# A row-recurrent convolution on one core: chain 0 leads by three rows, and GpSimd copies and normalises first chunks

**Profiler page.** How to read it: one execution, slowest core, us unless ns; L and a number is a source line. 1 busy time by engine, 2 the same in 40 slices (tenths; PEclk the granted TensorE clock), 3 DMA queues, 4 the chain that set the end, 5 groups by cost and what they waited for, 6 DMA issues and landing times.

```text
span 2031.5 us, 28137 instructions
## 1 busy us (share of the span) xinstructions
PE 1955.1 (96%) x8806; PEld 1658.8 (82%) x8806; DVE 1789.2 (88%) x3444; ACT 1600.6 (79%) x2910; POOL 554.9 (27%) x301
## 2 busy tenths in 40 slices
PE   1599999999999999999999999999999999999998
PEld 0478888888888888888888888888888888888887
DVE  5888888889988888989998888988998888888887
ACT  6789999998988879987798889888656665666553
POOL 1022222222222222222222222222222222222223
PEclk6799999999999999999999999999999999999999
DMA  9946655666556545665466655566223423342322
GB/s 392 371 137 209 200 195 171 196 213 235 171 182 212 177 138 176 215 195 176 162 209 194 195 164 163 184 194 222 100 98 130 162 98 112 130 148 98 122 98 74
DMA packets 220627, 356.30 MB, mean 175 GB/s; under 512 B 8384, under 2 KB 203968, under 8 KB 220480
## 3 DMA queue, kind: packets, MB, share of 16 engines
q1 hardware_dynamic: 220480, 354.51, 53.2%
HBM read 236.52 MB, written 117.96 MB: 174 GB/s over the span
## 4 chain that ended last, share of the span: by engine, by line
PE 94%; DMA 2%; DVE 2%; ACT 2%; issue 1%; SPq 0%; POOLq 0%; POOL 0%; DVEq 0%; ACTq 0%
PE y_ps L423 56%; PE one_ps L423 19%; PE minus_ps L423 19%; DMA xr<-in_x 2%; DVE bn L710 1%; ACT unused L587 1%; ACT xn L539 1%; ACT unused L596 0%; DVE z L813 0%; DVE e L823 0%; ACT positive L567 0%; SPq L304 0%; DVE xn L891 0%; DVE z L825 0%; DVE e L841 0%
## 5 line engine op out<-in xcount | busy, mean ns | idle before, releaser
L413 POOL TENSOR_TENSOR xr<-positive,xr 128x800 f32<-128x800 f32 (+1 forms) x292 | 545.2, 1867 | 1471.6 <-DVE middle L834 1051.8
L423 PE MATMUL y_ps<-ends,w 128*128 128x264 f32 (+3 forms) x3504 | 787.2, 381 | 1.8 <-DVE ends L848 1.8
L539 ACT ACTIVATE xn<-xr,norm 128x102 f32<-128x102 f32 x1520 | 777.3, 586 | 4.4 <-DVE norm L772 4.4
L423 PEld LDWEIGHTS y_ps<-ends,w 128*128 128x128 f32 x3504 | 656.9, 190 | 106.4 <-issue 2.7
L423 PE MATMUL y_ps<-e,w 128*128 128x264 f32 (+3 forms) x1752 | 440.1, 388 | 11.0 <-DVE e L823 6.4
L423 PE MATMUL one_ps<-middle,w 128*128 128x264 f32 (+3 forms) x1752 | 439.3, 387 | 5.1 <-ACT plus_one L551 5.0
L423 PE MATMUL minus_ps<-middle,w 128*128 128x264 f32 (+3 forms) x1752 | 437.5, 386 | 0.0
L423 PEld LDWEIGHTS y_ps<-e,w 128*128 128x128 f32 x1752 | 330.9, 191 | 75.1 <-DVE e L823 10.0
L423 PEld LDWEIGHTS one_ps<-middle,w 128*128 128x128 f32 x1752 | 331.3, 191 | 66.5 <-issue 5.6
L564 ACT ACTIVATE positive<-y_ps 128x272 f32<-128x272 f32 (+1 forms) x292 | 155.6, 533 | 285.2 <-DVE z L813 270.7
L423 PEld LDWEIGHTS minus_ps<-middle,w 128*128 128x128 f32 x1752 | 331.2, 191 | 59.2
(11 more groups left out here) (65 smaller groups left out, 682.5 us busy)
## 6 DMA issues: line engine op xcount, KB each, us to landing
xr<-in_x SPq DMA_DIRECT2D x96, 1200.0 KB, 8.9
out<-xr SPq DMA_DIRECT2D x95, 1200.0 KB, 6.5
stat_in<-in_x SPq DMA_DIRECT2D x116, 900.0 KB, 5.6
xr<-in_x SPq DMA_DIRECT2D x12, 900.0 KB, 12.7
out<-xr SPq DMA_DIRECT2D x3, 400.0 KB, 3.9
xr<-in_taps SPq DMA_DIRECT2D x1, 576.0 KB, 15.0
bias_col<-in_bias SPq DMA_DIRECT2D x1, 0.5 KB, 15.5
```

Of the source, the lines that this page charges most:

```text
L413: nc.gpsimd.tensor_tensor(x_row(c, n, lo, hi), positive[lane][:, lo:hi, :], x_row(c, n, lo, hi), ALU.add).then_inc(row_final[lane], 1)
L423: return nc.tensor.matmul(bank, weight, moving, start=start, stop=stop, skip_group_check=True)
L539: last = nc.scalar.activation(rows_n, rows, ACT.Identity, scale=norm[c][:, g % 2, 0, b:b + 1], bias=norm[c][:, g % 2, 1, b:b + 1])
```

**Starting point.**

| what | us |
|---|---|
| median of 3 runs (2031.27 to 2034.41) | 2032.06 |
| profiled execution, its own time | 2033.2 |
| its span | 2031.5 |
| TensorE busy in the span | 1955.1 |
| VectorE / ScalarE / GpSimd busy | 1789.2 / 1600.6 / 554.9 |
| chain 0's first normalising begins | 53.0 |
| chain 1's last VectorE statistics begin, end | 89.92, 92.07 |
| TensorE's first products of step 3 begin | 115.84 |
| TensorE's last ends products of the last two single rows begin | 2014.72, 2022.41 |

**Reference program.**

```python
def conv_row(row):      # 9 taps along W, 128 -> 128 channels
    return conv_general_dilated(row, w, window_strides=(1,), padding=[(4, 4)], ...)

def step(carry, x_row):
    out = relu(conv_row(x_row + carry) + bias[None, :, None])
    return (out, out)

# x: (64, 128, 36, 100) f32; group norm: 32 groups of 4 channels, per image
xn = group_norm(x, eps=1e-5)
_, outs = lax.scan(step, zeros, rows_of(xn))     # 36 rows, each needs the row before
result = x + outs
```

**Modification.** LEAD goes from 2 to 3. The chunk of the first three rows is no longer loaded by itself: GpSimd copies those rows, for chain 0 two chunks and for chain 1 one, out of the half images that were loaded for the statistics. GpSimd also normalises chain 0's second chunk, which ScalarE did before in step 2. The order of ScalarE's and VectorE's first operations is interleaved anew, half images go to other slots, and the weights are loaded behind nine half images.

```diff
-    LEAD = 2
+    LEAD = 3
...
-        read_from(1, g, H * (g - 1) - 4)
+        read_from(1, g, H * (g - 2) + AGGREGATE + LEAD + 1)
...
-    def norm_part(c, k, at):
-        if c == 0 and k == 1:
-            return (0, G) if at == R - 1 else (0, 0)
+    def norm_part(at):
         return ((0, 3), (3, 6), (6, 8))[at]
...
-        CHUNK_OF_SLOT = {SLOTS: (0, 1), SLOTS + 1: (0, 2), SLOTS + 2: (1, 1)}
+        CHUNK_OF_SLOT = {SLOTS: (0, 2), SLOTS + 1: (1, 1), SLOTS + 2: (1, 2)}
+        WEIGHTS_SLOT = FIRST_SLOTS - 1
+        COPIED = (2, 1)
...
+            def slot_free(slot, behind):
+                if behind:
+                    c, g, j = behind
+                    sp.wait_ge(stat_taken[slot], half_use[behind] + 1)
+                    if g == 0 and j % 2 == 0:
+                        sp.wait_ge(rows_copied, copies_by(c, j // 2))
+                elif slot == WEIGHTS_SLOT:
+                    sp.wait_ge(weights_step, WEIGHT_STEPS)
...
-            for j in range(FIRST_SLOTS):
+            for j in FIRST_ORDER[:WEIGHTS_BEHIND]:
                 load_half(0, 0, j)
...
-            for c in CHAINS:
-                for j in FIRST_ORDER[FIRST_SLOTS if c == 0 else 0:-4]:
-                    load_half(c, 0, j)
-                load(c, 0)
-                for j in FIRST_ORDER[-4:]:
-                    load_half(c, 0, j)
+            for j in FIRST_ORDER[WEIGHTS_BEHIND:]:
+                load_half(0, 0, j)
+            for j in FIRST_ORDER:
+                load_half(1, 0, j)
...
+            def copy_rows(c, b):
+                slot, count = half_slot[c, 0, 2 * b], COPIED[c]
+                pool.wait_ge(stat_loaded[slot], 16 * (half_use[c, 0, 2 * b] + 1))
+                nc.gpsimd.tensor_copy(
+                    xr[c][:, 0:count, b, :],
+                    half_in(slot)[:, 0:count * R * W].rearrange("p (k n) -> p k n", k=count),
+                ).then_inc(rows_copied, 1)
...
+            def normalise_second(b):
+                for rows, rows_n in image_planes(0, 1, b):
+                    last = nc.gpsimd.tensor_scalar(rows_n, rows, norm[0][:, 0, 0, b:b + 1],
+                                                   norm[0][:, 0, 1, b:b + 1], ALU.mult, ALU.add)
+                last.then_inc(second_normalised, 1)
+
+            clear_rows(0)
+            for b in range(G):
+                copy_rows(0, b)
+            clear_rows(1)
+            copy_rows(1, 0)
+            copy_rows(1, 1)
+            pool.wait_ge(stats_step[0], STAT_STEPS)
+            for b in range(G):
+                normalise_second(b)
+                if b == MIDDLE:
+                    copy_rows(1, 2)
...
+            final(0, 0)
+            copy_rows(1, 5)
+            final(1, 0)
...
             row_ends(1)
-            for j in halves_1[4:7]:
+            for lane in LANES:
+                row_begins(lane, 2)
+            take_pieces(1, halves_1[3])
+            take_pieces(1, halves_1[4])
+            row_ends(2)
+            for j in halves_1[5:7]:
                 take_pieces(1, j)
```

More of the change, by code:

```diff
@@ L184, in conv_scan_kernel @@
         rows_cleared = sem("rows_cleared")
+        rows_copied = sem("rows_copied")
         weights_step = sem("weights_step")
@@ L204, in conv_scan_kernel @@
         first_normalised = sem("first_normalised")
+        second_normalised = sem("second_normalised")
         first_norm_ready = sem("first_norm_ready")
@@ L256, in conv_scan_kernel @@
         FIRST_NORM_1 = (0, 4)
-        half_slot, half_use = {}, {}
-        uses = [0] * FIRST_SLOTS
-        CHUNK_OF_SLOT = {SLOTS: (0, 1), SLOTS + 1: (0, 2), SLOTS + 2: (1, 1)}
+        half_slot, half_use, half_behind = {}, {}, {}
+        CHUNK_OF_SLOT = {SLOTS: (0, 2), SLOTS + 1: (1, 1), SLOTS + 2: (1, 2)}
+        WEIGHTS_SLOT = FIRST_SLOTS - 1
+        uses, latest = [0] * FIRST_SLOTS, [None] * FIRST_SLOTS
         def half_in(slot):
@@ L272, in place_half @@
             half_use[c, g, j] = uses[slot]
+            half_behind[c, g, j] = latest[slot]
             uses[slot] += 1
+            latest[slot] = (c, g, j)
         FIRST_ORDER = list(range(2 * G - 4)) + [2 * G - 4, 2 * G - 2, 2 * G - 3, 2 * G - 1]
-        for c in CHAINS:
-            for i, j in enumerate(FIRST_ORDER):
-                place_half(c, 0, j, (2 * G * c + i) % FIRST_SLOTS)
-        first_uses = list(uses)
+        FREE_ORDER = (6, 4, 5, 0, 1, 2, 3)
+        for i, j in enumerate(FIRST_ORDER):
+            place_half(0, 0, j, i % WEIGHTS_SLOT)
+        for i, j in enumerate(FIRST_ORDER):
+            place_half(1, 0, j, FREE_ORDER[i % FIRST_SLOTS])
+        last_first = list(latest)
         for c in CHAINS:
@@ L284, in conv_scan_kernel, with copies_by, loads_of @@
                     place_half(c, g, j, 2 * c + j % 2)
+        COPIED = (2, 1)
+        def copies_by(c, b):
+            return G * c + b + 1
+        def loads_of(c, k):
+            return len(range(k % XS, k + 1, XS)) - (k % XS < COPIED[c])
         def summed(c, g):
@@ L295, in conv_scan_kernel @@
         WEIGHT_STEPS = 6
+        WEIGHTS_BEHIND = 9
         @block.sync
         def _(sp):
+            def slot_free(slot, behind):
[6 more added lines that the diff above has]
+                    sp.wait_ge(weights_step, WEIGHT_STEPS)
             def load_half(c, g, j):
-                slot, use = half_slot[c, g, j], half_use[c, g, j]
+                slot = half_slot[c, g, j]
                 b, half = divmod(j, 2)
-                if use:
-                    sp.wait_ge(stat_taken[slot], use)
+                slot_free(slot, half_behind[c, g, j])
                 sp.dma_start(
@@ L335, in _ @@
             sp.dma_start(bias_col[:, :], bias.rearrange("(c one) -> c one", one=1)).then_inc(weights_loaded, 16)
-            for c in CHAINS:
-                for j in FIRST_ORDER[FIRST_SLOTS if c == 0 else 0:-4]:
-                    load_half(c, 0, j)
-                load(c, 0)
-                for j in FIRST_ORDER[-4:]:
-                    load_half(c, 0, j)
+            for j in FIRST_ORDER[WEIGHTS_BEHIND:]:
+                load_half(0, 0, j)
+            for j in FIRST_ORDER:
+                load_half(1, 0, j)
             for slot in range(SLOTS, FIRST_SLOTS):
                 c, k = CHUNK_OF_SLOT[slot]
-                sp.wait_ge(stat_taken[slot], first_uses[slot])
+                slot_free(slot, last_first[slot])
                 load(c, k)
[L348 to L354, removed]
+            for c in CHAINS:
+                for j in range(2):
+                    load_half(c, 1, j)
             for step in range(STEPS):
@@ L402, in _, with clear_rows @@
                                     channel_multiplier=-1).then_inc(mask_ready, 1)
-            for c in CHAINS:
+            def clear_rows(c):
                 nc.gpsimd.memset(xn[c][:, :, :, :, :], 0.0).then_inc(rows_cleared, 1)
+            def copy_rows(c, b):
[5 more added lines that the diff above has]
+                ).then_inc(rows_copied, 1)
             def final(lane, step):
@@ L414, in final @@
                                         ALU.add).then_inc(row_final[lane], 1)
-            for step in range(STEPS):
+            def normalise_second(b):
[14 more added lines that the diff above has]
+                    copy_rows(1, 2)
+            copy_rows(1, 3)
+            copy_rows(1, 4)
+            final(0, 0)
+            copy_rows(1, 5)
+            final(1, 0)
+            copy_rows(1, 6)
+            copy_rows(1, 7)
+            for step in range(1, STEPS):
                 for lane in LANES:
@@ L531, in normalise @@
                 if first == 0 and (c or k):
-                    act.wait_ge(x_loaded[c][k % XS], 16 * (k // XS + 1))
+                    if loads_of(c, k):
+                        act.wait_ge(x_loaded[c][k % XS], 16 * loads_of(c, k))
+                    else:
+                        act.wait_ge(rows_copied, copies_by(c, G - 1))
                     act.wait_ge(stats_step[c], STAT_STEPS * (g + 1))
@@ L619, in normalised_in @@
                         continue
-                    first, end = norm_part(c, k + 1, at)
+                    first, end = norm_part(at)
                     if step >= ROWS:
@@ L642, in _ @@
                     take_half(0, 2 * b + half)
-            take_half(1, halves_1[0])
+            take_sum(1, 0, halves_1[0])
             roots(0, 0)
-            act.wait_ge(rows_cleared, len(CHAINS))
-            act.wait_ge(x_loaded[0][0], 16)
+            take_square_sum(1, 0, halves_1[0])
+            act.wait_ge(rows_cleared, 1)
+            act.wait_ge(rows_copied, copies_by(0, G - 1))
             act.wait_ge(stats_step[0], STAT_STEPS)
@@ L649, in _ @@
                 normalise(0, 0, first, end).then_inc(first_norm_ready, 1)
+            take_sum(1, 0, halves_1[1])
             act.wait_ge(weights_loaded, 32)
-            take_half(1, halves_1[1])
+            take_one(0, 0)
+            take_square_sum(1, 0, halves_1[1])
+            take_one(1, 0)
             take_half(1, halves_1[2])
```

(42 more changed lines are left out.)

**Forecast.** TensorE, gapless from 115.8 us, was taken as the bound: about 3.5 us gained at start and end, about 12 us lost in nine later gaps, net 8 us slower. Forecast 2040 us, range 2027 to 2047.

**After the run.**

| | before | after |
|---|---|---|
| median us (range, runs) | 2032.24 (2031.27 to 2034.41, 4) | 2045.53 (2045.12 to 2046.08, 4) |
| span of the profiled execution | 2031.5 | 2044.0 |

The account below looks back on a forecast made before the run.

Parts of the forecast that it names:

- Slower, and why: Whole kernel: slower by 8 us net, 2040 us; chance of slower 0.66, within 0.2% 0.17, faster 0.17.
- the second positive part had 0.9 us in hand: ScalarE, every third step: that margin before TensorE wants the bank turns into ending about 1.1 us too late.
- two more images, 2 us: ScalarE, between the positive parts in steps with a third reading: three images normalised instead of one, about 2 us more.
- The sum of the gaps: TensorE, every third step until the first reading pass ends: nine gaps of 1.2 to 1.6 us, about 12 us lost.
- this delay too: Behind the second positive part: the take of one_ps comes 2 us later, so VectorE's ends reach TensorE late too.
- Start and end: Before TensorE is gapless and in the last single rows: about 3.5 us gained in sum.
- a first row about 2 us earlier: Start: chain 0's statistics no longer wait for a chunk load of about 3 us; first row some 2 us earlier.
- chain 1's statistics about 4 us later: Start: VectorE has three rows instead of two ahead of chain 1's last statistics; chain 1 starts some 4 us later.
- 6.7 us of work saved: Start: the third row done ahead of chain 1 saves 6.7 us of work afterwards.
- a normalising wait of about 2 us gone: Start: next row need not wait for ScalarE's normalising of chain 0's second chunk, about 2 us saved.
- 1 us more for a third single row: End: one more row of chain 1 runs alone, taking 7.7 instead of 6.7 us.
- The strongest way to the other side: ScalarE's lateness is absorbed before TensorE needs it, or the start gains more than summed: about 2027 us.

**Why the prediction was right in its mechanism and too small in one term.**

**The main cause.** ScalarE reads each finished row out of TensorE's y_ps banks (its positive part, one for each of the two lanes in a step), and only then can TensorE write the next products into that bank. With a lead of three rows instead of two, the step in which ScalarE fits in a third statistics reading (one pass over a half image) is also a step in which it normalises three images of chain 1, not one, between its two positive parts. The second positive part then frees TensorE's bank too late, and TensorE, which was busy for all of the 380 us from 120 to 500 us before, loses 1.6 to 1.9 us in each of ten steps, about 16.6 us in all. Shown: with nothing but that reading, and the loads ordered by it, moved to the next step the changed kernel took 2029.0 instead of 2045.5 us; and the kernel before, with nothing but the same reading moved into such a step, took 2050.0 instead of 2032.5 us and showed the same ten waits of 10.7 us in sum. With the reading left in place and one of the three images normalised ahead of the first positive part instead, 9.6 of the 16.5 us came back, with the same work for ScalarE in the step; its load in the step as a sum can thus explain 6.9 us at most.

**Slower, and why: right.** The forecast was 2040 us within 2027 to 2047, with two thirds of the chances on slower. Measured: 2045.5 us. It rested on a count of ScalarE's operations between two fixed points: the second positive part had 0.9 us in hand, and two more images, 2 us, would not fit. Four more normalising operations, two for each image, took 1.93 us (2.98 against 1.05), and TensorE waited 1.0 to 1.25 us for the positive part, about the 1.1 us foretold. The Trainium skill (PSUM — Partial Sum Buffer, "Engine vs sequencer instructions") states that ScalarE's queue is strictly first in, first out. The trace agrees: in one of these steps VectorE's operation that the positive part waits for started at 132.13 us and took 1.00 us, but the positive part started only at 135.88 us, when normalising and the reading ahead of it were through.

```profile
132.13 1.00 DVE L883 SCALAR_TENSOR_TENSOR z<-y_ps,xn 128x816 f32<-128x816 f32 x1
...
135.88 0.54 ACT L621 ACTIVATE positive<-y_ps 128x272 f32<-128x272 f32 x1
```

**The sum of the gaps: mis-sized.** The prediction had nine steps of 1.2 to 1.6 us, about 12 us together. There were ten. The tenth, at 554.6 us, belongs to the readings for chain 1's group after the next, which begin before the third reading stops being allowed; the prediction counted the readings for the next group alone. And seven of them cost 1.6 us, the top of the range, three about 1.85 us: the wait for the bank moved TensorE by 1.16 us (1.40 us in the three), the ends products, the last 24 of a step, came another 0.28 us late, and the restart after each of the two pauses took 0.07 us. The ends products wait for VectorE, and VectorE for the operation that ScalarE does right behind its second positive part, reading the bank one_ps; the prediction had foreseen this delay too. About 16.6 instead of about 12 us makes up 4.6 of the 5.5 us by which 2040 fell short; another 0.5 is that 12 - 3.5 = 8.5 us was put at 8. The rest was not traced.

**Start and end: right in the sum.** The prediction had 3.5 us gained, from a first row about 2 us earlier, chain 1's statistics about 4 us later, 6.7 us of work saved, a normalising wait of about 2 us gone, and 1 us more for a third single row. Measured: the first normalising begins 3.3 us earlier (49.7 instead of 53.0 us), VectorE's last statistics of chain 1 end 4.1 us later, TensorE's pause of 1.86 us behind ScalarE's normalising is gone, and the single rows at the end follow each other after 7.69 us. Start and end together gain 3.5 us in the profiles, and the changed kernel with only the third reading moved came out 3.5 us under the kernel before. That the two agree so closely is in part luck: this kernel also keeps three waits of 0.5 us for VectorE at the changes of group, for which the prediction has no term. How the gain divides between the copies, the longer lead and GpSimd's normalising was not tried.

**The strongest way to the other side**, that ScalarE's lateness is absorbed, didn't happen: between positive part and product there is no second buffer, and TensorE had no idle time to give. Absorption takes slack at that one place: with one image moved ahead of the first positive part, ScalarE's own wait of 0.72 us there was used up, and the kernel took 2035.9 us. Nor did the start gain more than was added up: start and end together gained the 3.5 us forecast.

**What to carry to other kernels.**

An engine that is busy 90% of the time (ScalarE: 342 of the 380 us from 120 to 500) can still stop a full one; in the kernel before it was busy for 349.5 of these 380 us, and TensorE did not wait for it once. So count what its fixed order puts between two results that others wait for, not its load per step. When a change shifts the phase of one periodic job (here a chain's normalising by one step in three), look up every other periodic job whose phase was chosen against it (here the third reading) and move it too: that one line made this change faster instead of slower.

**What the runs showed of the hardware that was not expected.**

While GpSimd normalised the second chunk beside them (49.7 to 61.0 us, 0.71 us each on average), two of VectorE's operations with two inputs from SBUF on 128x272 elements (L893, L904) took 0.53 to 0.59 us instead of the 0.44 us of the kernel before, and its eight normalising operations 2.88 instead of 2.61 us. A third operation with two inputs from SBUF (L895) kept its 0.43 us, and operations on the PSUM banks took 0.27 to 0.31 us (0.29 to 0.31 before). From 62.7 to 65.9 us, with GpSimd's normalising over, L893 and L904 took 0.44 us again. That GpSimd was the cause was not tried.

```profile
49.72 2.88 DVE L961 TENSOR_SCALAR xn<-xr,norm 128x102 f32<-128x102 f32 x8
...
53.04 0.59 DVE L893 TENSOR_TENSOR e<-z 128x272 f32<-128x272 f32 x1
53.55 0.43 DVE L895 TENSOR_TENSOR z<-z 128x272 f32<-128x272 f32 x1
54.02 0.53 DVE L904 SCALAR_TENSOR_TENSOR middle<-z 128x272 f32<-128x272 f32 x1
```

TensorE's granted clock after a pause differed between two executions with the same order of TensorE's work. In both it was 1.00 of full speed from 104 to 116 us, with TensorE busy for 9.7 of these 12 us. In the profile of the kernel before, a pause of 1.86 us ended at 115.84 us; in the kernel before with its reading moved, the same pause of 1.86 us ended at 115.78 us. The two stretches behind it: length, then busy time and number of instructions of TensorE, its weight loads, VectorE, ScalarE and GpSimd, then the granted clock, the DMA share and GB/s, first of the kernel before:

```profile
116.00:118.00 2.00, 2.00 (x6) 1.60 (x7) 1.97 (x3) 2.00 (x5) 0.00 (x0) 0.61 0.03 8
118.00:120.00 2.00, 2.00 (x6) 1.47 (x6) 1.93 (x4) 2.00 (x5) 0.00 (x0) 0.54 0.00 0
```

and of the one with its reading moved:

```profile
116.00:118.00 2.00, 2.00 (x10) 1.55 (x10) 1.97 (x3) 2.00 (x5) 0.00 (x0) 1.00 0.04 8
118.00:120.00 2.00, 2.00 (x11) 1.69 (x10) 1.93 (x4) 2.00 (x5) 0.00 (x0) 1.00 0.00 0
```

The first fell nearly to the lower of the clock's two levels (1.2 and 2.4 GHz), the second stayed at the upper one. From the first group's start to the third's the one took 4.49 us, the other 2.85: 1.6 us that a comparison of single profiles has to allow for. They lie in the full steps of the kernel before, against which those of the changed kernel lost 16.0 us; without them that loss would be 17.6 us. What decided between the two levels, these runs don't show.
